# Grouped convolution on eight cores: leads of normalising, statistics and loads three chunks smaller, means and variances half a convolution later

**Profiler page.** One profiled execution on the slowest core, in us unless ns is written; L12 is line 12 of the kernel. 1 busy time (PEld: TensorE's weight loads), 2 busy tenths in 40 slices (PEclk: granted clock), 3 DMA queues, 4 the chain that ended last, 5 costly groups with the idle time before them and its releaser, 6 DMA issues.

```text
span 224.9 us, 9593 instructions; the slowest of 8 cores (220.7 to 224.9 us)
## 1 busy us (share of the span) xinstructions
PE 203.3 (90%) x4127; PEld 164.2 (73%) x4127; DVE 174.5 (78%) x406; ACT 161.0 (72%) x254; POOL 109.7 (49%) x120
## 2 busy tenths in 40 slices
PE   0088899899999999989999999999999999999990
PEld 0044489769997689647999978997787779897640
DVE  3778888999979798868889797988889664554561
ACT  7245898979888788767888887888887887423220
POOL 9836867565645454545545454545545545300000
PEclk9999999999999999999999999999999999999996
DMA  6898989999999999999999999999899575744134
GB/s 155 237 318 297 285 276 375 307 352 251 380 338 351 362 330 380 288 401 382 399 378 396 329 383 347 374 324 381 288 355 398 220 277 217 279 180 155 60 122 169
DMA packets 30714, 68.02 MB, mean 302 GB/s; under 512 B 3616, under 2 KB 20768, under 8 KB 30672
## 3 DMA queue, kind: packets, MB, share of 16 engines
q1 hardware_dynamic: 28656, 59.25, 76.0%
q0 software_dynamic: 1872, 7.98, 9.2%
q10 hardware_dynamic: 144, 0.17, 0.2%
HBM read 19.05 MB, written 18.87 MB: 169 GB/s over the span
## 4 chain that ended last, share of the span: by engine, by line
PE 81%; DVE 6%; DMA 5%; SPq 2%; ACT 1%; issue 1%; POOL 1%; DVEq 0%; ACTq 0%
PE y_ps L751 60%; PE out_ps L764 19%; DMA stacked<-split 3%; DMA images<-x 3%; DVE piece_stats L542 2%; DVE images L640 1%; SPq L315 1%; ACT split L453 1%; DVE y_sb L633 1%; PE stat_ps L783 1%; PE stat_ps L775 1%; POOL split L399 1%; SPq L293 0%; DVE chan_stats L546 0%; ACT y_sb L469 0%
## 5 line engine op out<-in xcount | busy, mean ns | idle before, releaser
L751 PE MATMUL y_ps<-stacked,conv_w 128*32 128x480 f16 (+1 forms) x2880 | 183.6, 361 | 1.9 <-issue 1.2
L751 PEld LDWEIGHTS y_ps<-stacked,conv_w 128*32 128x32 f16 x2880 | 129.8, 96 | 25.1 <-issue 2.7
L399 POOL TENSOR_TENSOR split<-xn_piece,split 128x480 f16<-128x480 f32 (+1 forms) x75 | 76.9, 1029 | 65.5 <-ACT split L453 63.5
L764 PE MATMUL out_ps<-y_sb,mix_w 128*32 128x480 f16 (+1 forms) x960 | 89.2, 358 | 0.1
L469 ACT ACTIVATE y_sb<-y_ps,y_scale 128x480 f16<-128x480 f32 (+1 forms) x80 | 51.4, 643 | 44.4 <-PE y_ps L751 44.3
L633 DVE SCALAR_TENSOR_TENSOR y_sb<-y_ps,y_scale,y_sb 128x480 f16<-128x480 f32 (+1 forms) x80 | 55.1, 689 | 28.5 <-ACT y_sb L469 28.1
L453 ACT ACTIVATE split<-images,norm_bias,norm_scale 128x480 f16<-128x480 f32 (+1 forms) x80 | 60.2, 761 | 2.8 <-DVE norm_bias L584 2.8
L764 PEld LDWEIGHTS out_ps<-y_sb,mix_w 128*32 128x32 f16 x960 | 49.5, 96 | 7.7 <-DVE images L640 0.6
L447 ACT ACTIVATE xn_piece<-images,norm_bias,norm_scale 128x480 f32<-128x480 f32 (+1 forms) x71 | 53.9, 761 | 0.0
L542 DVE BATCH_NORM_STATS2 piece_stats<-images 128x6 f32<-128x480 f32 (+1 forms) x80 | 49.4, 630 | 3.6 <-DMA images<-x 3.5
L640 DVE SCALAR_TENSOR_TENSOR images<-out_ps,images 128x480 f32<-128x480 f32 (+1 forms) x80 | 50.0, 628 | 0.0
(11 more groups left out here) (40 smaller groups left out, 49.9 us busy)
## 6 DMA issues: line engine op xcount, KB each, us to landing
stacked<-split SPq DMA_DIRECT2D x35, 375.0 KB, 4.8
out<-images SPq DMA_DIRECT2D x49, 240.0 KB, 5.8
images<-x SPq DMA_DIRECT2D x48, 240.0 KB, 6.5
stacked<-split SPq DMA_DIRECT2D x35, 224.5 KB, 4.6
images<-x SPq DMA_DIRECT2D x16, 432.0 KB, 6.5
out<-images SPq DMA_DIRECT2D x15, 432.0 KB, 6.4
stacked<-split POOLq DMA_DIRECT2D x13, 375.0 KB, 6.5
stacked<-split POOLq DMA_DIRECT2D x13, 224.5 KB, 5.8
```

What stands on the lines that cost most here:

```text
L399: nc.gpsimd.tensor_tensor(rows(split[:, m % NR, 1, :], at, ROWS[c]), xn(t).rearrange("p (r w) -> p r w", w=HW), rows(split[:, m % NR, 0, : ...
L751: mm = nc.tensor.matmul(y_ps[WIDE * j:WIDE * (j + 1), t % YR, 0:ROWS[c] * HW], conv_w16[:, j, k, :], rows(stacked[:, m % ER, j, :], BASE + ...
L764: mm = nc.tensor.matmul(out_ps[own, t % OR, 0:n], mix_w16[:, w, own], y_sb[:, t % YS, y, 0:n], start=(k == 0), stop=(k == 2))
```

**Starting point.**

- time, median of 3: 225.82 us (225.47 to 225.98)
- the profiled execution's own time: 226.67 us
- its span on the slowest core (core 0): 224.9 us
- spans of the 8 cores: 220.7 to 224.9 us
- TensorE (PE) busy: 203.3 us, 90%
- VectorE (DVE) busy: 174.5 us, 78%
- ScalarE (ACT) busy: 161.0 us, 72%
- GpSimd (POOL) busy: 109.7 us, 49%
- DMA: 68.02 MB, mean 302 GB/s
- chain that ended last: PE 81%, DVE 6%, DMA 5%

**Task.**

```python
def _dwconv(x, k): ...            # depthwise, SAME padding
yc = _dwconv(xc, cen_tensor)                               # 32 channels, 3x3
yh = _dwconv(xh, dir_tensor[:, None, :])                   # 24 channels each, 5 taps along a line
yv = _dwconv(xv, dir_tensor[:, :, None])
yd1 = _dwconv(xd1, dir_tensor[:, :, None] * eye)
yd2 = _dwconv(xd2, dir_tensor[:, :, None] * eye[:, ::-1])
mix = lambda Wm, t: jnp.einsum('oc,bchw->bohw', Wm, t)
out_cen = mix(cen2cen, yc) + mix(par2cen, yh + yv) + mix(dia2cen, yd1 + yd2)
od_cen = mix(cen2dir, yc)
out_dirs = [od_cen + mix(dir2dir, t) for t in (yh, yv, yd1, yd2)]

g = v.reshape(B_, G, C_ // G, H_, W_)                      # G = 32
m = jnp.mean(g, axis=(2, 3, 4), keepdims=True)
s = jnp.var(g, axis=(2, 3, 4), keepdims=True)
gn = ((g - m) / jnp.sqrt(s + eps)).reshape(v.shape)

x = x + _L0_conv_ref(_gn(x), ...)
```

**Patch.** The constants for how far ahead chunks are normalised, measured and loaded go from 11, 18 and 22 steps to 8, 15 and 19, and the two lists by which the first steps work up to them are cut. For images from 3 on (but the one in SLIPPED) the group means move from behind the convolution of step CHAIN_STEP + 1 into the middle of that of step CHAIN_STEP + 2, and the variances from the middle of the latter to behind it; VectorE's gap and spread move behind the chunk statistics of their step. The means of image 2 move likewise from the middle of convolution 1 to behind it. The last waits of SyncE are taken in another order.

```diff
-NORMALISED = [10, 10, 10, 12, 13, 15, 15, 17, 19, 20, 20, 22, 23, 24]
-NORM_AHEAD = 11
-MEASURED = [15, 16, 17, 19, 20, 21, 22, 24, 25, 27, 28, 29]
-STATS_AHEAD = 18
-LOAD_AHEAD = 22
+NORMALISED = [10, 10, 10, 12, 13, 15, 15]
+NORM_AHEAD = 8
+MEASURED = [15]
+STATS_AHEAD = 15
+LOAD_AHEAD = 19
...
             for s in range(XR):
-                for q in range(len(QUARTERS)):
+                for q in reversed(range(len(QUARTERS))):
...
                     if (step, place) == (0, 2):
                         channel_stats(m)
-                    if (step, place) == (1, 1):
+                    if (step, place) == (1, 1 if m in SLIPPED else 2):
                         channel_gap(m)
                         channel_spread(m)
...
             def middle_statistics(t):
-                if t == 1:
-                    means(2)
                 if t == 2:
                     variances(2)
                 for m in range(FIRST, B):
-                    if m in SLIPPED and t == CHAIN_STEP[m] + 2:
+                    if t == CHAIN_STEP[m] + 2:
                         means(m)
-                    if t == CHAIN_STEP[m] + (3 if m in SLIPPED else 2):
+                    if m in SLIPPED and t == CHAIN_STEP[m] + 3:
                         variances(m)
 
             def late_statistics(t):
+                if t == 1:
+                    means(2)
                 for m in range(FIRST, B):
-                    if m not in SLIPPED and t == CHAIN_STEP[m] + 1:
-                        means(m)
+                    if m not in SLIPPED and t == CHAIN_STEP[m] + 2:
+                        variances(m)
```

**Outcome.** The edit saved 0.95% of the run time.

The changed kernel took 224.79 us in the median of 20 runs, the kernel before 226.61 us in 20 runs beside it: a ratio of 0.9905, 95% interval 0.9885 to 0.9925. By the ratio that is 2.15 us less (0.95%); forecast were 0.6 us. The two medians lie 1.82 us apart; the ratio is of fast executions alone and leaves out one of the kernel before, of 256.65 us.

A forecast was written before the change was run, and what follows sets the result against it. The prediction took the kernel to be bound by TensorE where the change acts. Its terms, -0.7 - 0.2 + 0.3 = -0.6 us, gave 225.2 us, range 224.2 to 226.8.

The forecast's parts named there:

- The steady stretch: Running convolutions, images 12.03 us apart: TensorE's own matmuls form the chain, so no lead of another engine can shorten it.
- TensorE's wait for the channel statistics of image 4: Early steps: TensorE idles 0.72 us before the group means; statistics due two steps later, means three, win 0.7 us.
- The means of image 2, half a convolution later: At the start: taking these group means half a convolution later may win 0.1 us.
- The margin of the stacked copies: First half's last chunk: normalised six steps ahead, not nine; 1.8 us margin at median landing; 0.3 us allowed.
- The late ones: Stacked copies with the longest landing, 8.5 us, come 0.2 us too late; 0.3 us allowed for a few such waits.
- The turned order of the last waits: SyncE's last waits, taken in another order, may win 0.1 us.
- The sum -0.6 us: Whole kernel: -0.7 us for statistics, -0.2 us for image 2's means and last waits, +0.3 us for late copies.
- first two terms: Early waits of TensorE: 0.7 us won at the channel statistics, 0.1 us at the means of image 2.
- a price of 0.3 us: Stacked copies: the smaller margin was allowed 0.3 us for a few waits on late landings.

**Why the kernel became faster, and where the prediction was off.**

The main cause: in three of the first ten steps the old lists made VectorE take the statistics of two chunks to build a lead of 18 steps, on top of its share of the running convolutions, and TensorE, which sets the end, stood still for it. Profile of core 1 from 38 to 46 us (us, then busy time of PE, PEld, DVE, ACT and POOL, clock, DMA share, GB/s), before and then changed:

```profile
38.00:46.00 8.00, 7.21 (x161) 5.66 (x155) 7.89 (x18) 7.99 (x13) 4.33 (x5) 1.00 0.87 299
```

```profile
38.00:46.00 8.00, 8.00 (x179) 7.92 (x173) 7.30 (x18) 5.99 (x11) 2.13 (x2) 1.00 0.74 268
```

VectorE was busy for 7.89 of 8 us, and TensorE got through 161 matmul records where it now gets through 179. On every core this cost about 1.2 us between the first and the 13th mix. ScalarE was full too, 7.99 of 8 us, so it is a rival, but it isn't needed: with the old leads of statistics and loads put back into the changed kernel, and normalising's left small, ScalarE was busy for 4.57 us of this window, and still the stretch from the first to the 13th mix grew by 1.8 us and the ratio rose from 0.9905 to 0.9959. With only the loads' lead put back it was 0.9869. No run has normalising's old list alone.

A second part is the long stretch behind the 13th mix, where TensorE has fewer gaps: about 1.0 us of a core's time goes with normalising's lead. Two kernels with the same early stages show it, which differ in this lead (8 or 11 steps) and in the order of the last waits, and took 0.9959 and 1.0003 of the time before: a core's mean span over all executions was 0.5 us below that of the kernel before in one, and 0.5 us above it in the other.

Point by point:

- **The steady stretch can't be shortened by a lead: right for its pace, not for its gaps.** Images follow each other 12.03 us apart before and 12.02 us after, but see the last point.
- **TensorE's wait for the channel statistics of image 4 goes away: right in mechanism, sized too small.** The prediction took the idle time of the matmul row, 0.7 us. The runs show 1.2 us (from the first to the 13th mix, on cores without a late copy, 29.78 us before and 28.58 us with the smaller leads alone). On core 3 the row of the weight load at the same instant says 1.28 us where that of the matmul says 0.80 us. By the Trainium skill (Perfetto Trace Analysis, "Tensor Engine Instruction"), the end of a TensorE row is computed from the size of the instruction and not observed; this trace agrees in so far as the matmul row's idle time is 0.4 us short of the 1.2 us lost.
- **The means of image 2, half a convolution later, win 0.1 us: right in sign, six times too small.** They win 0.6 us (8.22 to 7.60 us from the first convolution to the first mix); with the smaller leads alone this stage stays at 8.13 us. On core 3, where the stage got 0.42 us shorter, the matmul row says 0.28 us; the weight-load row says 0.77 us, and is right only less the 0.31 us that weight loads wait there instead in the changed kernel.
- **The margin of the stacked copies, thought to cost 0.3 us: no such cost in the steady stretch.** The median margin was foreseen well, 1.8 us: the low part's first halves now land 2.1 us ahead of their convolution in the median, 8.6 us before. The late ones weren't there: the least margin is 0.1 us, and after the first 50 us no chain of a core with the new normalising lead of 8 has a stacked copy in it. The prediction took the longest landing, 8.5 us, from a row that counts SyncE's earlier copies too; GpSimd's own took 7.7 us at most on that core. With 0.1 us left, it is luck that none came late. Late copies do occur in the first images: in the changed kernel four cores take 12.7 to 14.0 us from the first to the sixth mix instead of 11.9. They are the startup's own copies, which the leads don't move; so part of what VectorE gave back is held up there by DMA.
- **The turned order of the last waits, 0.1 us: not seen.** From VectorE's last addition to the end it takes 3.0 to 4.7 us before and 2.9 to 5.0 us after. No run has this order alone.
- **Not foreseen: fewer gaps in the long stretch.** See the last section; from the 13th to the 73rd mix 144.91 us became 144.06 us in the median of the profiled cores. By the pair of kernels above it is about 1.0 us, give or take 0.5 us, and the prediction, which held that no lead can shorten this stretch, has no term for it.

The sum -0.6 us thus failed at its first two terms, both sized too small (0.7 us for 1.2 us, 0.1 us for 0.6 us), at a price of 0.3 us that wasn't paid, and at the missing term of the gaps. The median stages of the one profiled execution got 0.6, 0.9, 0.1 and 0.9 us shorter, 2.5 us together; the second is 0.9 us and not 1.3 us for the late copies. That the time itself, 224.79 us, lies only 0.4 us from the forecast 225.2 us is partly luck: the forecast started from 225.82 us, and the kernel before took 226.61 us beside the changed one.

The later place of means and variances is worth little by itself: alone it took 1.0003 of the time before (0.9973 to 1.0034). It took out both early waits, and TensorE lost 1.6 us a few steps later at the variances of image 4, whose spread stood behind the same two statistics on VectorE. With the smaller leads it keeps the 0.6 us at the start. The smaller leads alone took 0.9914 of the time.

**What to carry to other kernels.**

A software pipeline that builds up its lead while the consumer already runs pays for it with the helper engine's spare time: look at the busy share of each helper in the ramp, not in the span. Either begin with the smaller lead, or let it grow by one item in several steps once the ramp is over: with the lead grown back so slowly, the same leads as before took 0.9886 of the time, where the statistics' lead alone, built in a hurry, had cost 1.8 us; what they still cost, 0.6 us of a core's mean span, is hardly more than the noise of 0.5 us. And size a wait of TensorE from start to start of the same work in an unhindered step, and look for the wait that takes its place. The idle time of a matmul row was too short each time here (0.28 for 0.42 us, 0.80 for 1.2 us); that of the weight load was within 0.1 us once the wait in its place was taken off.

**What the hardware showed beyond that.**

TensorE has gaps in the long stretch in which it waits for nothing that the profile shows. In the chain of core 0 before (start us, us, what):

```profile
97.42 1.01 issue
```

and in its timeline:

```profile
98.44 0.80 PE L751 MATMUL y_ps<-stacked,conv_w 128*32 128x480 f16 x10 [1.01 <-issue]
98.44 0.32 PEld L751 LDWEIGHTS y_ps<-stacked,conv_w 128*32 128x32 f16 x9 [1.48 <-issue]
```

In the trace's DMA records a block of 16 KB on the instruction queue lands at 97.0 us, 1.4 us before the gap ends; the gaps of about 1 us at 84.9 us (core 2) and 84.1 us (core 4) end 1.4 us after such a landing too. By the Trainium skill (Runtime: NRT & Kernel Launch, "Instruction fetch mechanics") each engine refills its instructions in blocks of 16 KiB by a DMA queue of its own, mostly hidden; the block size agrees with the trace, and here, if the gaps are such refills, it isn't always hidden. In the seven kernels' profiles all 28 gaps of TensorE of this kind over 0.15 us between 50 and 212 us end 1.3 to 1.6 us after such a landing, while the landings are about 6 us apart. That these gaps are late instruction fetches is an inference from those distances; no run took the fetches away.

They are more frequent with the longer normalising lead. The three kernels that end with a normalising lead of 11 (before, later means alone, slow growth) have 21 of the 28 on 24 cores (10, 6 and 5), and the four with a lead of 8 have 7 on 32 cores, 5 of them with the smaller leads alone. Why the lead of normalising matters to it wasn't tested, and the slowly growing kernel was still as fast as the changed one within the intervals.
